# Two-layer graph kernel: five of sixteen score groups on VectorE, fewer table loads, an earlier first pair of features, and layer-2 products placed later in five blocks

## What was changed

Score groups 3, 6, 9, 12 and 15 are computed on DVE by a broadcast product and a sum over each row, with the score vector broadcast to all partitions by one more small transfer. The conversion to bytes no longer saturates, and the activation that brings in the exponential's table stands behind the last square root of the prologue. The first two tiles of the features are made ahead of the rest, and the other groups' features are made earlier in block 0; the mean's products, its copy and the weights' scale move later in block 0. POOL's running sum waits for the normalisation instead of TensorE. In blocks 2 to 6 (from zero) the direct units stand in the last 24 positions or so: in block 2 at 10, 13, 16, ... 31 instead of 3, 7, 11, ... 31, in block 3 from 9 instead of 2, in blocks 4 and 5 from 9 instead of 1, in block 6 from 8 instead of 1.

```diff
+BY_DVE = (3, 6, 9, 12, 15)
+BY_PE = [k for k in range(NCH) if k not in BY_DVE]
+NPE = len(BY_PE)
...
+EARLY = 2
...
     if i == 1:
         at = [19, 23, 27, 31]
+    elif i < NB - 1:
+        at = [UB - 1 - (old - 1 - k) * 24 // old for k in range(old)]
     else:
         at = [UB - 1 - (old - 1 - k) * UB // old for k in range(old)]
...
+        across = rise[:, 1, 0:2 * D].rearrange("p (k d) -> p k d", k=2)
+        product = tmp[:, :, :].rearrange("p (k t) d -> p k t d", k=2)
...
                     nc.scalar.activation(a8[:, n % KEPT, :], raw[:, n % RAW, :], ACT.Copy, scale=MARK,
-                                         saturate=True).then_inc(kept, 1)
+                                         saturate=False).then_inc(kept, 1)
...
                         nc.scalar.activation(std0[:, span(c)], var0[:, span(c)], ACT.Sqrt).then_inc(rooted0, 1)
+                    if c == NLC - 1:
+                        nc.scalar.activation(warm[:, :], std0[:, 0:1], ACT.Exp, scale=0.0).then_inc(warmed, 1)
...
-                nc.scalar.activation(warm[:, :], std0[:, 0:1], ACT.Exp, scale=0.0).then_inc(warmed, 1)
-                convert(0)
-                convert(1)
+                for n in range(EARLY):
+                    convert(n)
...
-                weigh_values(0)
+                weigh_values(0, 0, 2)
+                weigh_values(0, 2, LC)
...
-                    if i == 0 and n % 4 == 3 and n // 4 + 1 < NLC:
+                    if i == 0 and n % 4 == 1 and n // 4 + 1 < NLC:
                         weigh_values(n // 4 + 1)
...
+                pool.dma_start(rise[:, 1, 0:2 * D], a_rows.partition_broadcast(P)).then_inc(across_in, 16)
...
-                    pool.wait_ge(norm_seen, (c + 1) * KC)
+                    pool.wait_ge(normed0, (c + 1) * LC)
...
+                    if g == 0:
+                        pool.wait_ge(weighted, 2)
+                        nc.gpsimd.tensor_copy(ef[:, 0:2, 0, :], h[:, 0:2, :]).then_inc(headed, 1)
...
-                    if g == 0:
+                    if g == 3:
                         for k in range(2):
                             pool.wait_ge(totalled, NLC + k)
...
+                def dot(k):
+                    at, m = k * CH, BY_DVE.index(k)
+                    dve.wait_ge(normed0, at + CH)
+                    dve.wait_ge(across_in, 16)
+                    if m:
+                        dve.wait_ge(dotted, m)
+                    dve.sem_inc(dve_step, 1)
+                    nc.vector.tensor_tensor(product, h[:, at:at + CH, 0:D].unsqueeze(1).to_broadcast([P, 2, CH, D]),
+                                            across.unsqueeze(2).to_broadcast([P, 2, CH, D]), ALU.mult
+                                            ).then_inc(multiplied, 1)
+                    dve.wait_ge(multiplied, m + 1)
+                    nc.vector.reduce_sum(hc[:, :, at:at + CH], product, AX).then_inc(dotted, 1)
...
-                    if c >= 3:
-                        for k in range((c - 3) * KC, (c - 2) * KC):
-                            take(k)
-                dve.wait_ge(taken, NCH)
+                    for k in range(max(c - 3, 0) * KC, max(c - 2, 0) * KC):
+                        if k in BY_PE:
+                            take(BY_PE.index(k))
+                    for k in range(max(c - 2, 0) * KC, min(c - 1, NLC) * KC):
+                        if k in BY_DVE:
+                            dot(k)
+                dve.wait_ge(taken, NPE)
+                dve.wait_ge(dotted, len(BY_DVE))
...
+                value_tails(0)
                 dve.wait_ge(risen, 2)
...
-                    if i == 0 and n % 4 == 1:
-                        value_tails(n // 4)
                     masks(n)
+                    if n == 0:
+                        value_tails(1)
+                    elif i == 0 and n % 4 == 2 and n // 4 + 1 < NLC:
+                        value_tails(n // 4 + 2)
...
-                    if i == 0 and pos == 8:
+                    if i == 0 and pos == 22:
                         dve.wait_ge(meant, 1)
...
-                    if i == 0 and pos == 12:
+                    if i == 0 and pos == 26:
                         weight_scale()
...
-                for k in range(NCH + 1):
-                    if k < NCH:
-                        pe.wait_ge(normed0, (k + 1) * CH)
-                        pe.sem_inc(norm_seen, 1)
+                for k in range(NPE + 1):
+                    if k < NPE:
+                        pe.wait_ge(normed0, (BY_PE[k] + 1) * CH)
...
-                    if i == 0 and n % 4 == 0:
-                        pe.wait_ge(tailed, n // 4 + 1)
-                    if i == 0 and pos == 4:
+                    if n < 2:
+                        pe.wait_ge(tailed, n + 1)
+                    elif i == 0 and n % 4 == 0:
+                        pe.wait_ge(tailed, 2 + n // 4)
+                    if i == 0 and pos == 18:
                         pe.wait_ge(totalled, NLC + 2)
```

More of the change, by code:

```diff
@@ L727, in pairs_of, with fast_layers @@
     return factors[:, :].rearrange("p (t k d) -> p t k d", t=NT, k=2)
-def fast_layers(nc, ident, x, adjG, a2, w1, bias, a8d, rise_row, part_row, x1, out, bad):
+def fast_layers(nc, ident, x, adjG, a2, a_rows, w1, bias, a8d, rise_row, part_row, x1, out, bad):
     FIN, WEIGH, NCK = 2 * TB, 5, len(CHUNKS)
@@ L765, in fast_layers @@
         var0, std0, rstd0, shift0 = (ph.sb(n, [P, NT]) for n in ("var0", "std0", "rstd0", "shift0"))
-        h1c, h2c, nh2, z, srise, off, src, srcs = (
-            ph.sb(n, [P, NT]) for n in ("h1c", "h2c", "nh2", "z", "srise", "off", "src", "srcs"))
+        hc = ph.sb("hc", [P, 2, NT])
+        h1c, h2c = hc[:, 0, :], hc[:, 1, :]
+        nh2, z, srise, off, src, srcs = (
+            ph.sb(n, [P, NT]) for n in ("nh2", "z", "srise", "off", "src", "srcs"))
         grown, lifted, head = (ph.sb(n, [P, 2, NT]) for n in ("grown", "lifted", "head"))
@@ L792, in fast_layers @@
         made, loaded = ph.sem("made"), slots("loaded", NLC)
[L793 to L796, removed]
+        counted0, averaged0, biased0, rooted0, inverted0, shifted0, normed0 = named(
+            "counted0", "averaged0", "biased0", "rooted0", "inverted0", "shifted0", "normed0")
+        multiplied, dotted, turned0, hT_ready0, scored, taken, wide_one, totalled, meant, mean_out = named(
+            "multiplied", "dotted", "turned0", "hT_ready0", "scored", "taken", "wide_one", "totalled", "meant", "mean_out")
         ended0, crossed, spread, topped0, bounded, exped, paired, risen, rise_out, rowed, rowed_out, warmed = named(
@@ L800, in fast_layers @@
         weighted, headed, tailed = named("weighted", "headed", "tailed")
-        a_in = ph.pool_dma_sem("a_in")
+        a_in, across_in = ph.pool_dma_sem("a_in"), ph.pool_dma_sem("across_in")
         a8_in, used = slots("a8_in", SLOTS), slots("used", SLOTS)
@@ L930, in heads @@
                     act.wait_ge(scaled, 5)
-                    act.wait_ge(tailed, NLC)
+                    act.wait_ge(tailed, NLC + 1)
                     for k in range(2):
@@ L936, in heads, with weigh_values @@
                                              ACT.Copy, scale=scale[:, 0:1]).then_inc(upper, 1)
-                def weigh_values(g):
+                def weigh_values(g, first=0, to=LC):
                     act.wait_ge(scaled0, 1)
                     act.wait_ge(totalled, g + 1)
-                    for t in range(g * LC, (g + 1) * LC):
+                    for t in range(g * LC + first, g * LC + to):
                         nc.scalar.activation(h[:, t, :], h[:, t, :], ACT.Copy, scale=srcs[:, t:t + 1]
@@ L955, in _ @@
                         for k in range((c - 2) * KC, (c - 1) * KC):
[L956 to L959, removed]
-                nc.scalar.activation(warm[:, :], std0[:, 0:1], ACT.Exp, scale=0.0).then_inc(warmed, 1)
-                convert(0)
-                convert(1)
+                            if k in BY_PE:
+                                m = BY_PE.index(k)
+                                act.wait_ge(turned0, m + 1)
+                                if m >= 2:
+                                    act.wait_ge(scored, m - 1)
+                                nc.scalar.activation(hT[:, m % 2, :], bank[:, m % 2, :], ACT.Copy).then_inc(hT_ready0, 1)
+                for n in range(EARLY):
+                    convert(n)
                 act.wait_ge(bounded, 2)
@@ L972, in _ @@
                     i, pos, p = UNITS[n]
-                    if n >= 2:
+                    if n >= EARLY:
                         convert(n)
-                    if i == 0 and n % 4 == 3 and n // 4 + 1 < NLC:
+                    if i == 0 and n % 4 == 1 and n // 4 + 1 < NLC:
                         weigh_values(n // 4 + 1)
@@ L1026, in _ @@
                 for g in range(NLC):
+                    if g == 0:
+                        pool.wait_ge(weighted, 2)
+                        nc.gpsimd.tensor_copy(ef[:, 0:2, 0, :], h[:, 0:2, :]).then_inc(headed, 1)
                     pool.wait_ge(weighted, (g + 1) * LC)
```

(51 more changed lines are left out.)

## The program it belongs to

```python
def layer0(h, adj, a):                       # x: 8192 x 128, adj: 8192 x 8192 int32 of 0 and 1
    h1, h2 = h @ a[:128], h @ a[128:]        # the scores
    e = leaky_relu(h1 + h2.T, 0.01)
    return softmax(where(adj > 0, e, -9e15), axis=1) @ h

def layer1(V, adj, w1, w2, w3, bias):
    return (adj == 1) @ (V @ w1) + (adj == 2) @ (V @ w2) + (adj == 3) @ (V @ w3) + bias

h = relu(layernorm(x)); x = x + layer0(h, adj, a)
h = relu(layernorm(x)); x = x + layer1(h, adj, w1, w2, w3, bias)
```

## The kernel as it stood

| what | before |
|---|---|
| time, median of 3 (lowest to highest) | 1305.19 (1305.14 to 1305.35) |
| the profiled execution, its own time | 1306.03 |
| its span | 1304.4 |
| PE, DVE, ACT, POOL busy, share of the span | 95%, 71%, 45%, 5% |
| chain that ended last, by engine | PE 76%, DMA 14%, DVE 4%, ACT 4% |
| 0 to 63: PE, DVE, ACT busy | 40.95, 29.80, 39.53 |
| `row` copied (L1287), first load after it on its way | 81.43, 83.10 |
| 83 to 120: DMA share, GB/s | 1.01, 401 |
| 240 to 280: DMA share, GB/s | 1.02, 419 |
| 280 to 320: PE busy of 40.00, granted clock | 28.76, 0.87 |
| 400 to 440: PE busy of 40.00 | 39.36 |
| 440 to 1000: PE busy of 560 | 560 |

### One profiled run, no edit

One profiled execution on the slowest core, in us unless ns is written; L12 is line 12 of the kernel. 1 busy time (PEld: TensorE's weight loads), 2 busy tenths in 40 slices (PEclk: granted clock), 3 DMA queues, 4 the chain that ended last, 5 costly groups with the idle time before them and its releaser, 6 DMA issues.

```text
span 1304.4 us, 33507 instructions
## 1 busy us (share of the span) xinstructions
PE 1234.8 (95%) x14800; PEld 986.0 (76%) x14800; DVE 921.1 (71%) x1291; ACT 593.3 (45%) x536; POOL 63.1 (5%) x65
## 2 busy tenths in 40 slices
PE   4878979996999999999999999999999999999997
PEld 3878979995998898888888888888788654444443
DVE  6378898886879878977887788678766545564323
ACT  5777756655675576467357623762453010000000
POOL 3321100000000000000000000000000000000000
PEclk9999999998999999999999999999999999999999
DMA  9049999999999899789867966694664291973312
GB/s 324 17 170 420 420 418 414 419 418 421 350 405 418 346 364 420 300 294 422 357 259 282 420 259 257 255 419 181 233 231 182 69 367 57 332 281 137 140 54 67
DMA packets 91365, 378.24 MB, mean 290 GB/s; under 512 B 8576, under 2 KB 25024, under 8 KB 58448
## 3 DMA queue, kind: packets, MB, share of 16 engines
q1 hardware_dynamic: 76368, 348.19, 67.7%
q0 software_dynamic: 6400, 23.66, 5.2%
q10 hardware_dynamic: 8448, 4.20, 1.1%
HBM read 326.17 MB, written 49.84 MB: 288 GB/s over the span
## 4 chain that ended last, share of the span: by engine, by line
PE 76%; DMA 14%; DVE 4%; ACT 4%; issue 1%; SPq 0%; ACTq 0%; DVEq 0%
PE fp_bank L1409 18%; PE fp_bank L1381 14%; DMA fp_adj<-in_adjG 14%; PE fp_bank L1361 14%; PE fp_bank L1359 13%; PE fp_bank L1363 13%; ACT fp_a L893 2%; PE fp_bank L1457 1%; DVE fp_seen L1114 1%; PE fp_bank L1399 1%; DVE fp_both L1094 1%; ACT fp_values L952 1%; DVE fp_stats L1218 1%; PE fp_bank L1448 1%; PE fp_bank L1435 1%
## 5 line engine op out<-in xcount | busy, mean ns | idle before, releaser
L1094 DVE SCALAR_TENSOR_TENSOR fp_both<-fp_rise,fp_ranks,fp_a 128x1024 f32<-128x1024 f32 x512 | 633.5, 1282 | 182.4 <-issue 128.0
L1359 PE MATMUL fp_bank<-fp_ef,fp_both 128*128 128x129 f16 x4096 | 719.7, 220 | 19.8 <-DVE fp_ef L1211 13.6
L1361 PE MATMUL fp_bank<-fp_ef,fp_both 128*128 128x129 f16 x4096 | 720.0, 224 | 0.0
L1363 PE MATMUL fp_bank<-fp_ef,fp_both 128*128 128x129 f16 x4096 | 719.4, 219 | 0.0
L893 ACT ACTIVATE fp_a<-fp_adj 128x2048 fp8e4<-128x2048 int32 x256 | 479.2, 1906 | 142.4 <-DMA fp_adj<-in_adjG 133.4
L1359 PEld LDWEIGHTS fp_bank<-fp_ef,fp_both 128*128 128x128 f16 x4096 | 398.8, 97 | 35.4 <-issue 22.3
L1361 PEld LDWEIGHTS fp_bank<-fp_ef,fp_both 128*128 128x128 f16 x4096 | 401.3, 98 | 13.4 <-issue 0.3
L1363 PEld LDWEIGHTS fp_bank<-fp_ef,fp_both 128*128 128x128 f16 x4096 | 410.0, 100 | 0.0
L1381 PE MATMUL fp_bank<-fp_a,fp_values 128*128 128x512 fp8e4 x896 | 213.3, 381 | 11.2 <-ACT fp_part L906 11.2
L1409 PE MATMUL fp_bank<-fp_adj,fp_values 128*128 128x512 fp8e4 x832 | 184.8, 381 | 0.0
L1409 PEld LDWEIGHTS fp_bank<-fp_adj,fp_values 128*128 128x128 f16 x832 | 81.7, 98 | 95.3 <-issue 1.7
(11 more groups left out here) (116 smaller groups left out, 397.8 us busy)
## 6 DMA issues: line engine op xcount, KB each, us to landing
fp_adj<-in_adjG SPq DMA_DIRECT2D x256, 1024.0 KB, 14.5
a_scratch<-fp_a SPq DMA_DIRECT2D x144, 256.0 KB, 15.8
fp_adj<-a_scratch SPq DMA_DIRECT2D x52, 512.0 KB, 6.2
fp_both<-a_scratch SPq DMA_DIRECT2D x20, 512.0 KB, 6.5
fp_values<-in_x SPq DMA_DIRECT2D x8, 512.0 KB, 7.2
fp_xin<-in_x POOLq DMA_DIRECT2D x8, 512.0 KB, 6.0
x_scratch<-fp_xin POOLq DMA_DIRECT2D x8, 512.0 KB, 6.7
fp_ef<-x_scratch POOLq DMA_DIRECT2D x2, 2048.0 KB, 17.7
```

Of the source, the lines that this page charges most:

```text
L1094: nc.vector.scalar_tensor_tensor(out=both[:, n % MASKS, jj, :, :].rearrange("p w k -> p (w k)").bitcast(F32), in0=rise[:, i % 2, :], scala ...
L1359: nc.tensor.matmul(acc(i, t), hi, ef[:, j, 0, :], start=fresh, stop=False, skip_group_check=True)
L1361: nc.tensor.matmul(acc(i, t), hi, ef[:, j, 1, :], start=False, stop=False, skip_group_check=True)
L1363: last = nc.tensor.matmul(acc(i, t), lo, ef[:, j, 0, :], start=False, stop=False, skip_group_check=True)
```

## A guess before measuring

TensorE and VectorE scoring bound the first 83 us, the adjacency stream's rate until about 300 us, then TensorE without a gap. Sum: 1305.2 - 11.5 - 11 + 14 = 1297 us; range 1289 to 1304.

## Measured

New time over old: 1.004, so close to no change.

The changed kernel takes 1311.64 us (median of six runs, 1309.9 to 1312.36) against 1305.72 us for the kernel before (six runs, 1305.14 to 1307.14): 1.004 times as long, 95% interval 1.0028 to 1.0052, so slower by 5.9 us or 0.4%, with the interval clear of 1. The profiled execution took 1310.23 us, its span is 1308.4 us.

The account below looks back on a forecast made before the run.

Parts of the forecast that it names:

- The prologue: Before the adjacency stream: scoring ends about 10 us earlier and one table load goes, so about 11.5 us reach the stream.
- The step that failed: Prologue scoring: five fewer groups free 12.3 us on TensorE; VectorE, busy 29.8 of 63 us, takes 12 us more.
- The products' price: Prologue, VectorE: each moved group costs a product and a sum, each about 1.22 us, so 12 us.
- contention as a rival: Part of the strongest way to slower, 1311 us: contended VectorE saves only 7 us in the prologue; chance of slower 0.09.
- The table loads: Prologue: one 1.28 us table load stands before the first exponential on the path, and it goes.
- the two feature differences: Behind scoring: the row copy that releases the stream still stands behind three mask pairs and two feature differences.
- Block 2: Nearly all of TensorE's 11.2 us wait for partial sums before its first layer-2 product goes: 11 us gained.
- the two short waits on masks: Blocks 3 to 6: TensorE runs dry about 1.7 and 1.9 us in each block, 3.6 us together.
- Blocks 3 to 6: TensorE runs dry while VectorE makes masks, finish and statistics: 3.6 us in four blocks, 14 us lost.
- The rival with a slower clock: Blocks 3 to 6: waits also lower the granted clock, making them 6 us a block; 1311 us, chance of slower 0.09.

## Afterwards

### Why the prediction was wrong in the prologue, and how its sum held behind it

The forecast was 1297 us, faster, as a sum of three terms: 11.5 us gained in the prologue, 11 us gained in block 2, 14 us lost in blocks 3 to 6. The first was wrong in sign and size; the third held, and the second held in its number, by two terms that it left out and that nearly cancel.

**The prologue: forecast a gain of 11.5 us, measured a loss of 2.4 at the stream's start.** The step that failed was that five score groups less on TensorE let scoring end about 10 us earlier because VectorE "was busy 29.8 of 63 us and has the room". The engines' sums of work didn't set the prologue's time. It is a loop over engines in which each waits for the next: statistics and shifts on VectorE, normalisation and the copy out of PSUM on ScalarE, two or three groups on TensorE, the take on VectorE, and the next statistics. In VectorE's list of instructions the product and the sum were written behind the take. So they started only when TensorE was done, and they stood ahead of the statistics: a turn of two chunks grew from 12.4 to 14.5 us although TensorE had less to do, and scoring ended 3 us later (65.30 against 62.25). VectorE had the room, but in the time before the take: one product started at 37.30 though its chunk was ready by 32.26, and VectorE had idled 4.6 us between.

This is the main cause of the measured outcome, and it was shown by swapping the two statements: with the products ahead of the takes the same work ended scoring at 56.04 us, and the kernel took 1301.72 us instead of 1311.64. With the prologue's part of the change alone it took 1308.9 us, 3.3 more than before. Even well ordered, the prologue doesn't give the 11.5 us: the copy of `row` that releases the stream began at 74.32 us, 6.9 us earlier than the 81.22 before. Scoring ended 6.2 us earlier there, not 10. The trace of that run has one product with its sum (2.46 us) and the moved table load (1.28 us) still in its chain of waits, about the missing 3.8 us; no run takes either out, so this share is argued and not shown.

**The products' price.** They were forecast at 2.4 us each, product and sum. The sums took 1.22 us, but the products 1.22 or 1.23 only where GpSimd was still, and 2.25 to 2.43 beside its running sums. The trace shows one held almost wholly: product from 37.30 for 2.34 us, GpSimd's sum from 36.40 for 2.17, that is to 38.57. After that the product ran about 1.07 us more. The Trainium skill, GPSIMD Engine Reference, section "Specifications", says that GpSimd's interfaces to the on-chip memory are shared with VectorE, with contention where a VectorE instruction has two inputs there or runs in a 2-port mode. The trace agrees on the two inputs: with the products ahead of the takes a sum over a row, with one input, took its 1.22 us from 46.68 with GpSimd's sum beside it from 46.87 to 49.04. One input is no safe sign, though: the small addition to the variances (128x8, 0.17 us alone) took 1.60 us in the kernel before, from 25.62 to the end of GpSimd's sum at 27.2; whether it ran in a 2-port mode no run shows. The forecast named contention as a rival, at 7 us still gained in the prologue; in fact nothing was gained, for the reason above.

**The table loads: gone as forecast, but one moved into scoring.** Scoring's end to the first exponential took 4.97 us before (62.25 to 67.22) and 3.40 after (65.30 to 68.70), the load of 1.28 us gone from between and some more. Two more loads of the conversion went as well. The load that brings in the exponential's table stood behind ScalarE's last copy for the scores before (59.39); it now stands ahead of the last chunk's normalisation (49.26), in the chain that ends scoring, which the forecast didn't count. The gain behind scoring drowned in the later scores. The Trainium skill, ScalarE: Activation LUTs, section "What ACT_TABLE_LOAD costs", gives 1283 ns for a load. The trace agrees: every load here took 1.28 us.

**Behind scoring.** Up to the copy of `row` 0.9 us more were lost: the score row came 1.5 us later, the copy 2.4. The forecast took the two feature differences in front of the copy as standing there already; the kernel before has one between the score row and the copy (1.22 us), the kernel after two (1.81 and 1.22 us).

**Block 2: forecast a gain of 11 us, measured 10.5, in part by luck.** The wait of 11.2 us for the partial sums went. But the two short waits on masks that the forecast reckoned with in blocks 3 to 6 arise in block 2 as well, 3.3 us, which it left out. Left out too was what the long wait cost behind itself in the kernel before, where the granted clock was 0.50 from 304 to about 308.6 (chain of waits before, the same product behind the wait and later):

```profile
304.32 3.57 PE fp_bank L1381 x8
...
319.36 1.73 PE fp_bank L1381 x8
```

Some 4 us at half the clock are an estimated 2 us lost, so 11.2 + 2 - 3.3 makes about 10. What the forecast also left open is where the wait goes: TensorE then runs just behind the stream, and block 3 needs its first product late too. With only block 2 changed, 5.8 us of the wait came back in block 3, the clock fell behind it, and the kernel took 1302.99 us, 2.6 less than before. So the order of block 3 is a condition of the gain, not only a cost.

**Blocks 3 to 6: forecast a loss of 14 us, measured 13.9.** The two waits of each block were forecast at 1.7 and 1.9 us; the trace shows eight waits with 13.0 us in all, the longest 1.8, where the kernel before has 0.6 us in one. TensorE has three units before it, about 8.3 us, when VectorE begins 9.8 us of work in block 3: the third unit's masks, the finish of the last block, the fourth unit's masks (395.68 to 405.47). The layer-2 product that used to stand among the units had covered the difference, and a later one the statistics. With the new order kept in blocks 2 and 3 alone the kernel took 1297.43 us, 8.0 less than before, and blocks 4 to 6 were back at their old lengths.

**The rival with a slower clock.** It was said that each short wait may also lower the granted clock. It didn't: at the starts of blocks 3 and 6 the granted clock is 1.00 with 3.1 and 3.2 us of idle time in two pieces. Behind the longer wait of the kernel before it shows a fall (0.87 in 280 to 320, with 11.2 us of waiting).

The sum with measured terms: 2.4 lost at the stream's start, 10.5 gained, 13.9 lost makes 5.8 us lost; the measured difference is 5.9 us.

### What to carry to other kernels

Work moved to an engine with idle time pays only if the engine's instruction order puts it into that idle time: find the wait on that engine, and place the new work ahead of it, not behind. Read a loop over several engines as a turn (from one row of the chain to the next of the same kind), since busy shares don't show where the room is. Work that looks movable while one engine is busy throughout may be what covers another engine's handover; move it only in the blocks where a longer wait stands against it, and look at the next block for that wait.

### What the runs showed of the hardware that was not expected

A VectorE product of two tiles in on-chip memory was held for nearly as long as a GpSimd sum ran beside it: begun 0.08 us behind a sum of 2.18 us it took 3.18 us, where it takes 1.22 alone. Statistics of VectorE kept their times beside such a sum (eight in 1.55 us), and so did a sum over a row (1.22 us), but an addition to 128x8 values, in the kernel before, took 1.60 us instead of 0.17.

A conversion that saturates needed a table load behind an exponential (1.28 us at 60.91 and at 70.85), and another was needed for the next exponential (65.93); the same conversion without saturation needed none. The block's square root needed no load behind the saturating conversion (201.93) but one in the kernel after (204.42), so three loads went and one came in.

TensorE's granted clock stayed at 1.00 through pairs of idle times of up to 1.8 us, 5.6 us apart. Behind waits of 5.8 and 11.2 us it was 0.50, and eight products took 3.57 us instead of 1.73, about the ratio of 2.4 to 1.2 GHz.
